# Loading the adjacency matrix by user rows: 128-partition transfers of one 32-user row for all four item groups

## The chip, the cores and the metric

The kernel runs on one core of a Trainium2 chip. The metric is the device time of one execution in microseconds (us); lower is better. The core's engines work side by side and meet at semaphores: TensorE (PE in the profile; PEld is its weight load), VectorE (DVE), ScalarE (ACT), GpSimd (POOL) and SyncE (SP). SyncE and ScalarE each issue transfers between device memory (HBM) and on-chip memory (SBUF, 128 partitions) into a queue of their own; both queues are carried by the core's 16 DMA engines. In the profile q1 is the queue that carries SyncE's transfers and q10 the one that carries ScalarE's.

## The reference

N = 10000 users, 10000 items, feature width 128, all float32:

```
g    = relu(adj @ (item_feat @ W_item.T + b_item) + layernorm(x) @ W_user.T + b_user)
x1   = x + g
xt   = layernorm(x1)
# then a mixture of experts on xt: 8 experts, two of them per user,
# each LayerNorm -> 128x512 -> GELU -> 512x128, the two weighted by a softmax of the router
out  = x1 + expert_mix(xt)
```

`adj` is a dense 10000 x 10000 matrix, 400 MB. It is read once, and that is nearly all the traffic of the kernel (479.9 MB in all).

## The kernel before

**Items.** The 9984 items that fill whole tiles are cut into four groups of 2496 consecutive items (`NG` = 4, `GI` = 2496). A group owns 32 of the 128 partitions (`BLK` = 32). The 16 items over are handled apart (`rem_nat`). The 2496 items of a group are cut into six pieces of 416 (`PIECES` = 6, `J` = 416), so a piece has 416 items of each of the four groups, 1664 in all, or 13 tiles of 128 (`KP` = 13).

**Users.** They are taken in 20 chunks of 512 (the last has 288). A chunk is 16 rows of 32 users; half of a piece covers eight of them (`HR` = 8). So there are 12 halves in a chunk, and each is loaded into one of four slots of the tensor `nat` (`NAT` = 4).

**What a half holds.** `nat[g*32 + a, slot, r, j]` is the matrix element of user 32r + a of the half and of item j of group g's piece: partition g*32 + a, eight rows r, 416 values (1664 bytes) each. DVE then transposes 32x32 blocks from `nat` into `adjT` (L994), which puts the items on the partitions. PE multiplies: eight of a piece's 13 tiles by plain float32 matmuls (L824), five by three split float32r matmuls (L832, L834, L837), for which ACT makes the high part (`adj_high`, L599) and POOL the rest (`adj_rest`, L705).

**How it was loaded.** `load_adj` (L384 to L395) issued four transfers for a half, one for each group g: 32 partitions x 8 rows x 1664 bytes, 416 KB. SyncE issued groups 0 and 1, ScalarE groups 2 and 3. Each waits for `adj_turned`, that is until DVE has transposed what the slot held four halves earlier. Each transfer adds 16 to `nat_loaded[slot]`, and DVE waits for 4 x 16 more each time the slot is filled (L993). The first piece comes by `load_first` (L397): eight transfers of ScalarE, three at once and five between its copies for the item features. For piece 1 of chunk 0 SyncE issues all groups.

**What sets the order.** Each engine's program is written out by hand. SyncE: small constants, the item features (L410, 32 partitions each), then in each chunk the six pieces of the matrix, the user rows `xin` (L432) and the 16 items over (L493) after piece 1, and the store `x_kept` after piece 2. ScalarE: at piece i it issues its share of piece i + 2, then makes `adj_high` of piece i. DVE: at each piece two transposes, and between them LayerNorm and router work of this and earlier chunks. After the last chunk comes the expert phase, which reads rows gathered by expert and holds none of the matrix; its weights are loaded into `nat` once the last half has been transposed.

Of the kernel before, what the change touches and what calls it, by code (L numbers as in the profile page):

```python
# [37 lines left out]
BLK = 32  # L38
# [4 lines left out]
def graph_moe_kernel(nc, x, adj, item_feat, W_item, b_item, W_user, b_user,  # L43
# [4 lines left out]
    NG = P // BLK  # L48
    KT = N // P
    GI = KT * BLK  # L50
# [10 lines left out]
    START_LAST = N - U_LAST  # L61
    NAT = 4
    HR = R // 2
    SPLIT = 5
    WHOLE = KP - SPLIT
    TS = 2
# [21 lines left out]
    with ExitStack() as ctx:  # L88
# [295 lines left out]
                a = n % 2 * HR  # L384
                yield n % NAT, n + 1, n // NAT + 1, a, min(a + HR, k.n // BLK)

        def load_adj(eng, k, i, ranges):

            rows = k.rows(adj)
            for s, n, _, a, b in halves(k, i):  # L390
                after(eng, adj_turned, k.c * (2 * PIECES) + (n - NAT))
                for g in ranges:
                    eng.dma_start(nat[g * BLK:(g + 1) * BLK, s, 0:b - a, :],
                                  rows[a * BLK:b * BLK, g * GI + i * J:g * GI + (i + 1) * J]
                                  .rearrange("(r a) j -> a r j", a=BLK)).then_inc(nat_loaded[s], 16)  # L395

        def load_first(eng, parts):  # L397

            rows = adj[0:U, :]
            for s, g in parts:  # L400
                eng.dma_start(nat[g * BLK:(g + 1) * BLK, s, :, :],
                              rows[s * HR * BLK:(s + 1) * HR * BLK, g * GI:g * GI + J]
                              .rearrange("(r a) j -> a r j", a=BLK)).then_inc(nat_loaded[s], 16)

        def load_features(eng, ranges, parts):

# [50 lines left out]
        def _(sp):  # L457
# [15 lines left out]
            def step(k):  # L473
                k2 = k.back(2)
                starting = k.fixed and k.c == 0
                if k.fixed and k.c == CH:

                    sp.wait_ge(adj_turned, CH * (2 * PIECES))
                    sp.dma_start(w1_raw, W1.rearrange("e d h -> d e h")).then_inc(w1_loaded, 16)
                    for e in range(E):  # L480
                        sp.dma_start(w2_raw[:, e, :].rearrange("p (c d) -> p c d", c=HC), W2[e, :, :].rearrange("(c p) d -> p c d", p=P)
                                     ).then_inc(w2_loaded, 16)
                for i in range(PIECES):
                    if k.there and not (starting and i == 0):
                        load_adj(sp, k, i, range(NG) if starting and i == 1 else (0, 1))
                    if i == 1 and k.there:
                        after(sp, x1_ready, k.c - 1)
                        xr = k.rows(x)
                        move_rows(sp, k, lambda t, t0, m: xin[0:m, k.s, t, :], lambda t, t0, m: xr[t0:t0 + m, :],
                                  (xin[:, k.s, :, :], xr.rearrange("(t p) d -> p t d", p=P) if not k.last else None),  # L490
                                  x_loaded[k.s], 16)
                        after(sp, rem_turned, k.c)
                        sp.dma_start(rem_nat[:, 0:k.n // BLK, :],  # L493
                                     k.rows(adj)[:, REM0:N].rearrange("(r a) j -> a r j", a=BLK)
                                     ).then_inc(rem_loaded, 16)
                    if i == 2 and k2.there:
                        sp.wait_ge(x1_ready, k2.c + 1)
                        o = k2.rows(x1_dram)
                        move_rows(sp, k2, lambda t, t0, m: o[t0 + (0 if t else SKIP):t0 + m, :],
                                  lambda t, t0, m: x1[(0 if t else SKIP):m, k2.s, t, :],  # L500
                                  (o.rearrange("(t p) d -> p t d", p=P) if not k2.last else None, x1[:, k2.s, :, :]),
                                  x1_stored[k2.s], 16)
# [51 lines left out]

        @block.scalar
        def _(act):
            first_parts = [(s, g) for s in range(2) for g in range(NG)]
            load_first(act, first_parts[0:3])
            act.wait_ge(wT_psum, 2)
            act.activation(wiT[:], ps_x[:, 0:D], ACT.Copy).then_inc(wT_ready, 1)  # L560
            act.activation(wuT[:], ps_x[:, D:2 * D], ACT.Copy).then_inc(wT_ready, 1)
            for q in range(NQ):
                if q % 2 == 1 and q < 10:
                    load_first(act, first_parts[3 + q // 2:4 + q // 2])

                act.wait_ge(feat_turned, q + 1)
                after(act, h_psum, q - 1)
                w = P * len(item_groups[q]) - (P - BLK) * (q == NQ - 1)
                act.activation(featT[:, q % 2, 0:w], bank[4 + q % 2][:, 0:w], ACT.Copy).then_inc(featT_ready, 1)
# [7 lines left out]
            def step(k):  # L577
                k1, k2, nxt = k.back(1), k.back(2), k.back(-1)
                for i in range(PIECES):

                    if i < PIECES - 2 and k.there:
                        load_adj(act, k, i + 2, (2, 3))
                    if i >= PIECES - 2 and nxt.there:
                        load_adj(act, nxt, i + 2 - PIECES, (2, 3))
                    if i == 0 and k1.there:

                        act.wait_ge(acc_done, k1.c + 1)
                        after(act, g_turned, k1.c)
                        act.activation(gT[:, 0:k1.n], acc[k1.s][:, 0:k1.n], ACT.Relu,  # L589
                                       bias=bu_col[:, 0:1]).then_inc(g_ready, 1)  # L590
                    if i == 0 and k2.there:

                        act.wait_ge(xn2_turned, k2.c + 1)
                        after(act, logits_psum, k2.c)
                        act.activation(xn2T[:, 0:k2.n], ps_n2[:, 0:k2.n], ACT.Copy).then_inc(xn2T_ready, 1)
                    if k.there:
                        act.wait_ge(adj_turned, k.c * (2 * PIECES) + (2 * i + 2))
                        after(act, piece_used, k.c * PIECES + i)
                        act.activation(adj_high[:, :, 0:k.n], adjT[:, i % TS, WHOLE:KP, 0:k.n], ACT.Copy  # L599
                                       ).then_inc(adj_high_ready, 1)  # L600
                    if i == 1 and k.there:

                        act.wait_ge(xn1_turned, k.c + 1)
                        after(act, acc_done, k.c)
                        act.activation(xnT[:, 0:k.n], ps_x[:, 0:k.n], ACT.Copy).then_inc(xnT_ready, 1)
# [334 lines left out]
        def _(dve):  # L940
            dve.wait_ge(first_loaded, 16 * 3)
            for q in range(NQ):
# [12 lines left out]
                turns = range(q - FIRST_TURN, KP if q == NQ - 1 else q - FIRST_TURN + 1) if q >= FIRST_TURN else ()  # L955
                for j in turns:
                    if j == 0:
                        dve.wait_ge(nat_loaded[0], 16 * NG)
                        dve.wait_ge(nat_loaded[1], 16 * NG)
                    ins = dve.transpose(adjT[:, 0, j, :], nat[:, 0:2, :, :].rearrange("p s r j -> p (s r) j")  # L960
                                        [:, :, j * BLK:(j + 1) * BLK])
            ins.then_inc(adj_turned, 2)
# [23 lines left out]
            def step(k):  # L986
                k1, k2, k3 = k.back(1), k.back(2), k.back(3)
                for i in range(PIECES):
                    if k.there and not (k.fixed and k.c == 0 and i == 0):

                        after(dve, piece_used, k.c * PIECES + (i - TS + 1))
                        for s, n, loads, a, b in halves(k, i):
                            dve.wait_ge(nat_loaded[s], (k.c * (2 * PIECES // NAT) + loads) * (16 * NG))  # L993
                            dve.transpose(adjT[:, i % TS, :, a * BLK:b * BLK].rearrange("p k (r a) -> p r k a", a=BLK),  # L994
                                          nat[:, s, 0:b - a, :].rearrange("p r (k j) -> p r k j", j=BLK)
                                          ).then_inc(adj_turned, 1)
# [287 lines left out]
```

## Time and profile before

| | |
|---|---|
| median of 3 runs | 1792.8 us (1791.37 to 1794.31) |
| the profiled execution | 1791.84 us |
| its span (first to last instruction) | 1790.1 us |
| PE busy | 1668.9 us, 93% |
| DVE / POOL / ACT busy | 1525.4 / 1233.3 / 598.5 us |
| HBM traffic | 443.84 MB read, 35.37 MB written |
| matrix transfers, 416 KB each | 468 by SyncE, 468 by ScalarE |

The span has three stretches: the item features until about 56 us, the 20 chunks of matrix work until about 1370 us, then the experts and the final sum. Busy time is a share of the whole span, so the 93% of PE mixes them; the forty slices and the stretches asked for by time separate them. The DMA share is the mean busy share of the 16 DMA engines; as two queues can have a packet each under way on an engine, it may read above 1, and a high share says that the engines have work, not that they move bytes at their best. GB/s is what they moved.

### The profile page before, as it was taken

To read this page: it belongs to the slowest core of one execution; us is meant where nothing else is said; L and a number is where in the kernel's file an instruction comes from. 1 tells how busy PE (TensorE), PEld (TensorE's weight loads), DVE (VectorE), ACT (ScalarE), POOL (GpSimd) and SP (SyncE) were. 2 spreads that over 40 slices of the span, in tenths; PEclk is the share of its full clock that TensorE was granted. 3 is DMA by queue.
4 is the path that set the end of the run, shared out by engine and by line. 5 is a ranking of instruction groups with operands and counts; after the bars stand their busy time and mean duration, and the time that the engine had idled before them with its cause. 6 is when DMAs were issued, how large, how long until landed. Compare 5 with 4: busy or idle time off the path is not lost.

```text
span 1790.1 us, 23828 instructions
## 1 busy us (share of the span) xinstructions
PE 1668.9 (93%) x6278; PEld 1059.1 (59%) x6278; DVE 1525.4 (85%) x2512; ACT 598.5 (33%) x549; POOL 1233.3 (69%) x1115
## 2 busy tenths in 40 slices
PE   5899999999999999999999999999997599999960
PEld 5555555555555555555555555555565478888850
DVE  2778898998998998998998998998988678888855
ACT  2322222222222222222222222222222288888850
POOL 0476568678678678678778768768777447787870
PEclk9999999999999999999999999999998599999995
DMA  9999999999999999999999999999976732222218
GB/s 211 298 316 325 324 314 318 325 316 326 327 304 335 318 322 329 330 310 330 328 317 325 328 317 324 332 315 316 337 224 198 181 89 83 81 83 80 83 58 349
DMA packets 346818, 479.90 MB, mean 268 GB/s; under 512 B 34233, under 2 KB 337937, under 8 KB 346001
## 3 DMA queue, kind: packets, MB, share of 16 engines
q1 hardware_dynamic: 204816, 250.33, 47.6%
q10 hardware_dynamic: 130880, 206.22, 35.1%
q0 software_dynamic: 11072, 22.76, 3.8%
q8 instruction: 23, 0.38, 0.1%
q14 instruction: 27, 0.21, 0.0%
HBM read 443.84 MB, written 35.37 MB: 268 GB/s over the span
## 4 chain that ended last, share of the span: by engine, by line
PE 63%; DVE 15%; issue 7%; POOL 7%; DMA 4%; SPq 3%; DVEq 0%; ACT 0%; POOLq 0%; ACTq 0%
PE bank L824 31%; DVE adjT L994 8%; PE bank L928 6%; PE bank L916 6%; PE bank L837 5%; PE bank L832 5%; PE bank L834 5%; POOL y_slots L776 2%; DVE xn L982 2%; POOL adj_rest L705 2%; PE bank L419 2%; SPq L410 2%; DMA y_far<-y_slots 2%; POOL expert_regions L714 2%; PE bank L425 1%
## 5 line engine op out<-in xcount | busy, mean ns | idle before, releaser
L994 DVE STREAM_TRANSPOSE adjT<-nat 128x3328 f32<-128x3328 f32 x238 | 834.3, 3544 | 87.4 <-PE bank L837 87.4
L705 POOL TENSOR_TENSOR adj_rest<-adjT,adj_high 128x512 fp32r<-128x512 f32 (+1 forms) x600 | 733.2, 1254 | 212.1 <-ACT adj_high L599 212.1
L824 PE MATMUL bank<-adjT,h_rows 128*128 128x512 f32 (+1 forms) x1920 | 832.2, 586 | 3.5 <-DVE h_rows L965 3.0
L824 PEld LDWEIGHTS bank<-adjT,h_rows 128*128 128x128 f32 x1920 | 359.5, 190 | 417.2 <-issue 402.6
L599 ACT ACTIVATE adj_high<-adjT 128x2560 fp32r<-128x2560 f32 (+1 forms) x120 | 274.9, 2291 | 799.9 <-PE bank L837 799.7
L776 POOL DMA_INDIRECT y_slots<-spare,place_now x188 | 236.0, 1255 | 100.8 <-issue 60.7
L832 PE MATMUL bank<-adj_high,h_high 128*128 128x512 f32 (+1 forms) x600 | 278.3, 464 | 0.0
L837 PE MATMUL bank<-adj_rest,h_high 128*128 128x512 f32 (+1 forms) x600 | 235.1, 392 | 4.8 <-POOL adj_rest L705 3.4
L834 PE MATMUL bank<-adj_high,h_rest 128*128 128x512 f32 (+1 forms) x600 | 231.4, 386 | 0.0
L714 POOL DMA_INDIRECT expert_regions<-rows,dest x158 | 159.0, 1006 | 41.3 <-issue 40.7
L832 PEld LDWEIGHTS bank<-adj_high,h_high 128*128 128x128 f32 x600 | 112.9, 188 | 46.6 <-issue 27.7
L834 PEld LDWEIGHTS bank<-adj_high,h_rest 128*128 128x128 f32 x600 | 112.9, 188 | 46.2 <-issue 27.0
L837 PEld LDWEIGHTS bank<-adj_rest,h_high 128*128 128x128 f32 x600 | 112.5, 188 | 36.8 <-POOL adj_rest L705 14.1
L916 PE MATMUL bank<-x_hi,w1s 128*128 128x512 f32 x376 | 130.6, 408 | 3.0 <-DVE x_lo L1209 3.0
L635 ACT ACTIVATE nat<-bank,b1s 128x512 f32<-128x512 f32 x188 | 128.1, 689 | 0.6
L928 PE MATMUL bank<-h_hi,w2s 128*128 128x512 f32 x376 | 120.8, 402 | 2.0 <-DVE h_lo L1227 2.0
L692 POOL TENSOR_TENSOR ln_var_eps<-ln_mean_var,eps 128x4 f32<-128x4 f32 (+1 forms) x60 | 12.4, 207 | 147.8 <-DVE ln_mean_var L976 147.0
L1227 DVE TENSOR_TENSOR h_lo<-nat,h_hi 128x2048 fp32r<-128x2048 f32 x47 | 107.3, 2283 | 2.9 <-ACT h_hi L641 2.9
L641 ACT ACTIVATE h_hi<-nat 128x2048 fp32r<-128x2048 f32 x47 | 90.1, 1917 | 0.0
L589 ACT ACTIVATE gT<-bank,bu_col 128x512 f32<-128x512 f32 (+1 forms) x20 | 13.6, 678 | 212.1 <-PE bank L887 200.1
L916 PEld LDWEIGHTS bank<-x_hi,w1s 128*128 128x128 f32 x376 | 71.7, 191 | 18.6 <-DVE x_lo L1209 3.6
L928 PEld LDWEIGHTS bank<-h_hi,w2s 128*128 128x128 f32 x376 | 67.2, 189 | 14.2 <-issue 2.2
(151 smaller groups left out, 1470.2 us busy)
## 6 DMA issues: line engine op xcount, KB each, us to landing
nat<-in_adj ACTq DMA_DIRECT2D x468, 416.0 KB, 7.8
nat<-in_adj SPq DMA_DIRECT2D x468, 416.0 KB, 7.6
spare<-expert_regions SPq DMA_DIRECT2D x47, 260.0 KB, 2.9
y_near<-y_slots SPq DMA_DIRECT2D x3, 1792.0 KB, 10.4
xin<-in_x SPq DMA_DIRECT2D x19, 256.0 KB, 9.0
x_kept<-x SPq DMA_DIRECT2D x19, 256.0 KB, 10.0
h_rows<-in_L_gnn_item_feat SPq DMA_DIRECT2D x12, 256.0 KB, 8.7
y_slots<-spare,place_now POOLq DMA_INDIRECT x188
```

The costliest lines, as they stand in the source:

```text
L599: act.activation(adj_high[:, :, 0:k.n], adjT[:, i % TS, WHOLE:KP, 0:k.n], ACT.Copy).then_inc(adj_high_ready, 1)
L635: act.activation(h_full[:, k.s, m, :], bank[m][:], ACT.Gelu, bias=b1s[:, k.s, m:m + 1]).then_inc(gelu_ready, 1)
L705: pool.tensor_tensor(adj_rest[:, i % TS, WHOLE + j, 0:k.n], adjT[:, i % TS, WHOLE + j, 0:k.n], adj_high[:, j, 0:k.n].bitcast(F32), ALU.sub ...
L714: pool.indirect_dma_start(out=region_dram, out_offset=bass.IndirectOffsetOnAxis(ap=dest[0:m, k.s, n * 4 + t:n * 4 + t + 1], axis=0), in_=r ...
L776: pool.indirect_dma_start(out=y_slots, out_offset=bass.IndirectOffsetOnAxis(ap=place_now[:, k.s, t:t + 1], axis=0), in_=y_rows[:, k.s, t, ...
L824: pe.matmul(acc[k.s][:, 0:k.n], h_rows[:, i * KP + j, :], adjT[:, i % TS, j, 0:k.n], start=(i == 0 and j == 0), stop=False)
L832: pe.matmul(acc[k.s][:, 0:k.n], h_high[:, i, j, :], adj_high[:, j, 0:k.n], start=False, stop=False)
L834: pe.matmul(acc[k.s][:, 0:k.n], h_rest[:, at, :], adj_high[:, j, 0:k.n], start=False, stop=False)
L837: ins = pe.matmul(acc[k.s][:, 0:k.n], h_high[:, i, j, :], adj_rest[:, i % TS, WHOLE + j, 0:k.n], start=False, stop=False)
L916: ins = pe.matmul(bank[m][:], w1s[:, k.s, w, m * P:(m + 1) * P], xp[:, k.s, :], start=(n == 0), stop=(n == 2))
L928: ins = pe.matmul(bank[5][:], w2s[:, b.s, w, m * D:(m + 1) * D], hp[:, b.s, m, :], start=(m == 0 and n == 0), stop=(m == HC - 1 and n == 2))
L994: dve.transpose(adjT[:, i % TS, :, a * BLK:b * BLK].rearrange("p k (r a) -> p r k a", a=BLK), nat[:, s, 0:b - a, :].rearrange("p r (k j) - ...
```

## The change

`load_adj` no longer issues a transfer for a group of items but one for a row r of 32 users: all 128 partitions, one row of 1664 bytes in each, 208 KB. The destination is `nat[:, s, r - a, :]`, the source is the 32 user rows seen as group x user x item (`"a (g j) -> g a j"`). A half takes eight transfers, of which SyncE issues rows 0, 2, 4, 5 and 7, ScalarE rows 1, 3 and 6. `load_first` does the same for the first piece: 16 transfers, six at once and then two at each of the five places. DVE waits for as many transfers as the half has rows.

```diff
+    SP_ROWS, ACT_ROWS = (0, 2, 4, 5, 7), (1, 3, 6)
...
-        def load_adj(eng, k, i, ranges):
+        def load_adj(eng, k, i, mine):
 
             rows = k.rows(adj)
             for s, n, _, a, b in halves(k, i):
                 after(eng, adj_turned, k.c * (2 * PIECES) + (n - NAT))
-                for g in ranges:
-                    eng.dma_start(nat[g * BLK:(g + 1) * BLK, s, 0:b - a, :],
-                                  rows[a * BLK:b * BLK, g * GI + i * J:g * GI + (i + 1) * J]
-                                  .rearrange("(r a) j -> a r j", a=BLK)).then_inc(nat_loaded[s], 16)
+                for r in range(a, b):
+                    if r % HR in mine:
+                        eng.dma_start(nat[:, s, r - a, :], rows[r * BLK:(r + 1) * BLK, 0:NG * GI]
+                                      .rearrange("a (g j) -> g a j", g=NG)[:, :, i * J:(i + 1) * J]).then_inc(nat_loaded[s], 16)
...
-            for s, g in parts:
-                eng.dma_start(nat[g * BLK:(g + 1) * BLK, s, :, :],
-                              rows[s * HR * BLK:(s + 1) * HR * BLK, g * GI:g * GI + J]
-                              .rearrange("(r a) j -> a r j", a=BLK)).then_inc(nat_loaded[s], 16)
+            for r in parts:
+                eng.dma_start(nat[:, r // HR, r % HR, :], adj[r * BLK:(r + 1) * BLK, 0:NG * GI]
+                              .rearrange("a (g j) -> g a j", g=NG)[:, :, 0:J]).then_inc(nat_loaded[r // HR], 16)
...
-                        load_adj(sp, k, i, range(NG) if starting and i == 1 else (0, 1))
+                        load_adj(sp, k, i, range(HR) if starting and i == 1 else SP_ROWS)
...
-            first_parts = [(s, g) for s in range(2) for g in range(NG)]
-            load_first(act, first_parts[0:3])
+            load_first(act, range(0, 6))
...
-                    load_first(act, first_parts[3 + q // 2:4 + q // 2])
+                    load_first(act, range(5 + q, 7 + q))
...
-                        load_adj(act, k, i + 2, (2, 3))
+                        load_adj(act, k, i + 2, ACT_ROWS)
...
-                            dve.wait_ge(nat_loaded[s], (k.c * (2 * PIECES // NAT) + loads) * (16 * NG))
+                            dve.wait_ge(nat_loaded[s], k.c * (2 * PIECES // NAT) * (16 * HR) + loads * (16 * (b - a)))
```

Written as lists (step in elements, count), outermost first, the two sides of one transfer were, before: destination (13312, 32), (416, 8), (1, 416) and source (10000, 32), (320000, 8), (1, 416). They are now: destination (13312, 128), (1, 1), (1, 416) and source (2496, 4), (10000, 32), (1, 416).

On SyncE's queue the beginning of the program stood so before (the item features' last transfers, then piece 1 of chunk 0, the user rows and the 16 items over, then the rest of chunk 0 and what chunk 1 loads ahead of its own user rows):

```order
15 L410 DMA h_rows<-in_L_gnn_item_feat 32x10x128 x4
16 L414 DMA h_rows<-in_L_gnn_item_feat 32x128
17 L393 DMA nat<-in_adj 32x8x416 x8
18 L432 DMA xin<-in_x 128x4x128
19 L493 DMA rem_nat<-in_adj 32x16x32
20 L393 DMA nat<-in_adj 32x8x416 x24
```

and it stands so now:

```order
15 L409 DMA h_rows<-in_L_gnn_item_feat 32x10x128 x4
16 L413 DMA h_rows<-in_L_gnn_item_feat 32x128
17 L395 DMA nat<-in_adj 128x1x416 x16
18 L431 DMA xin<-in_x 128x4x128
19 L492 DMA rem_nat<-in_adj 32x16x32
20 L395 DMA nat<-in_adj 128x1x416 x60
```

So `xin` of chunk 0 stands behind 16 matrix transfers in the place of eight, and six pieces take 60 issues of SyncE in the place of 24.

On ScalarE's queue, at the end of the features and the first pieces of chunk 0, before:

```order
18 L574 ACTIVATE h_high<-h_rows 128x640 x6
19 L393 DMA nat<-in_adj 32x8x416 x4
20 L599 ACTIVATE adj_high<-adjT 128x2560
21 L393 DMA nat<-in_adj 32x8x416 x4
22 L599 ACTIVATE adj_high<-adjT 128x2560
```

and now:

```order
18 L572 ACTIVATE h_high<-h_rows 128x640 x6
19 L395 DMA nat<-in_adj 128x1x416 x6
20 L597 ACTIVATE adj_high<-adjT 128x2560
21 L395 DMA nat<-in_adj 128x1x416 x6
22 L597 ACTIVATE adj_high<-adjT 128x2560
```

Six issues stand ahead of each `adj_high` in the place of four. PE, DVE and POOL have the same instructions in the same order.

## Rows read from the trace of the kernel before

**Rows 1.** The page: busy digits of PE and DMA, and GB/s, forty slices.
```profile
PE   5899999999999999999999999999997599999960
DMA  9999999999999999999999999999976732222218
GB/s 211 298 316 325 324 314 318 325 316 326 327 304 335 318 322 329 330 310 330 328 317 325 328 317 324 332 315 316 337 224 198 181 89 83 81 83 80 83 58 349
```

**Rows 2.** Stretches: bounds, length, busy PE, PEld, DVE, ACT, POOL, PEclk, DMA share, GB/s.
```profile
0.00:60.00 60.00, 37.99 (x245) 34.27 (x246) 21.78 (x36) 19.30 (x31) 2.46 (x21) 0.90 1.11 211
533.50:600.20 66.70, 66.35 (x223) 37.83 (x222) 61.56 (x100) 15.57 (x9) 49.80 (x46) 1.00 1.01 322
0.00:1353.80 1353.80, 1326.76 (x4570) 777.61 (x4570) 1200.60 (x1835) 318.94 (x205) 952.26 (x878) 0.99 1.01 314
1353.80:1790.10 436.30, 342.13 (x1710) 281.53 (x1708) 324.82 (x678) 279.53 (x344) 281.06 (x238) 0.88 0.41 124
```

**Rows 3.** Chain of waits in order of time: start us, us, what.
```profile
326.32 7.06 PE bank L824 x16
...
393.02 7.06 PE bank L824 x16
```

**Rows 4.** Waits, whole span: who waited, for whom: us, times, longest us.
```profile
ACT adj_high L599 <- PE bank L837: 799.7, 100, 12.3
...
DVE adjT L994 <- PE bank L837: 87.4, 49, 4.0
...
PE bank L803 <- DMA h_rows<-in_L_gnn_item_feat: 10.7, 3, 5.9
...
DVE ln_stats L970 <- DMA xin<-in_x: 9.3, 3, 5.5
```

**Rows 5.** Waits of SyncE's queue.
```profile
SPq L393 <- DVE adjT L994: 1020.5, 230, 8.7
```

**Rows 6.** DMA issues: transfer, queue, count, KB each, us to landing.
```profile
nat<-in_adj ACTq DMA_DIRECT2D x468, 416.0 KB, 7.8
nat<-in_adj SPq DMA_DIRECT2D x468, 416.0 KB, 7.6
...
nat<-in_adj SPq DMA_DIRECT2D x12, 52.0 KB, 6.4
nat<-in_adj ACTq DMA_DIRECT2D x12, 52.0 KB, 6.7
```

**Rows 7.** Line L393: ns min/median/max of one issue, first and last start; landing.
```profile
L393 SPq DMA_DIRECT2D nat<-in_adj x480: 311/317/2203, 39.1 to 1347.0; - x160
...
DMA to landing us min/median/max: 3.9/7.6/17.8
```

**Rows 8.** Stretches, columns as in group 2: the fastest 5 us found in a chunk.
```profile
560.00:565.00 5.00, 5.00 (x19) 2.79 (x18) 4.71 (x2) 2.34 (x1) 4.60 (x6) 1.00 1.05 393
```

**Rows 9.** DMA view of 430 to 440 us in forty slices of 0.25 us.
```profile
DMA  9999999999999999999999999999999999999999
GB/s 439 366 366 380 253 206 233 253 213 226 206 233 266 280 266 226 206 226 233 226 273 220 233 220 339 386 380 379 300 220 220 233 360 373 393 413 386 446 379 340
```

**Rows 10.** Timeline of SyncE's queue, start: start us, us, line, transfer, count.
```profile
5.74 0.95 SPq L470 DMA_DIRECT2D wr_sb<-in_L_ffn_Wr  x1
...
28.33 9.84 SPq L410 DMA_DIRECT2D h_rows<-in_L_gnn_item_feat  x5
...
39.10 5.25 SPq L393 DMA_DIRECT2D nat<-in_adj  x8
44.39 1.97 SPq L432 DMA_DIRECT2D xin<-in_x  x1
```

**Rows 11.** Timeline of DVE and PE, start: what [idle before it <- releaser].
```profile
36.12 1.11 PE L803 MATMUL bank<-ident,h_rows 128*128 128x128 f32 x4 [5.87 <-DMA h_rows<-in_L_gnn_item_feat]
...
61.74 0.87 DVE L970 BATCH_NORM_STATS2 ln_stats<-xin 128x6 f32<-128x128 f32 x4 [5.51 <-DMA xin<-in_x]
...
74.24 0.66 PE L419 MATMUL bank<-ident,xn 128*128 128x128 f32 x4 [1.34 <-DVE xn L982]
```

More of the change, by code:

```diff
@@ L391, in load_adj @@
                 after(eng, adj_turned, k.c * (2 * PIECES) + (n - NAT))
-                for g in ranges:
-                    eng.dma_start(nat[g * BLK:(g + 1) * BLK, s, 0:b - a, :],
-                                  rows[a * BLK:b * BLK, g * GI + i * J:g * GI + (i + 1) * J]
-                                  .rearrange("(r a) j -> a r j", a=BLK)).then_inc(nat_loaded[s], 16)
+                for r in range(a, b):
+                    if r % HR in mine:
+                        eng.dma_start(nat[:, s, r - a, :], rows[r * BLK:(r + 1) * BLK, 0:NG * GI]
+                                      .rearrange("a (g j) -> g a j", g=NG)[:, :, i * J:(i + 1) * J]).then_inc(nat_loaded[s], 16)
         def load_first(eng, parts):
-            rows = adj[0:U, :]
-            for s, g in parts:
-                eng.dma_start(nat[g * BLK:(g + 1) * BLK, s, :, :],
-                              rows[s * HR * BLK:(s + 1) * HR * BLK, g * GI:g * GI + J]
-                              .rearrange("(r a) j -> a r j", a=BLK)).then_inc(nat_loaded[s], 16)
+            for r in parts:
+                eng.dma_start(nat[:, r // HR, r % HR, :], adj[r * BLK:(r + 1) * BLK, 0:NG * GI]
+                              .rearrange("a (g j) -> g a j", g=NG)[:, :, 0:J]).then_inc(nat_loaded[r // HR], 16)
         def load_features(eng, ranges, parts):
@@ L581, in step @@
                     if i < PIECES - 2 and k.there:
-                        load_adj(act, k, i + 2, (2, 3))
+                        load_adj(act, k, i + 2, ACT_ROWS)
                     if i >= PIECES - 2 and nxt.there:
-                        load_adj(act, nxt, i + 2 - PIECES, (2, 3))
+                        load_adj(act, nxt, i + 2 - PIECES, ACT_ROWS)
                     if i == 0 and k1.there:
@@ L957, in _ @@
                     if j == 0:
-                        dve.wait_ge(nat_loaded[0], 16 * NG)
-                        dve.wait_ge(nat_loaded[1], 16 * NG)
+                        dve.wait_ge(nat_loaded[0], 16 * HR)
+                        dve.wait_ge(nat_loaded[1], 16 * HR)
                     ins = dve.transpose(adjT[:, 0, j, :], nat[:, 0:2, :, :].rearrange("p s r j -> p (s r) j")
```

## The prediction

> **What bounds the kernel now.** I read the forty slices first [rows 1]. PE and DMA both show 9 from the fourth slice to the thirtieth, so either may be the bound. The stretches asked for by time decide it [rows 2]: in one chunk of 66.70 us PE is busy 66.35 us, DVE 61.56, POOL 49.80, ACT 15.57. The chunk period is 66.7 us: like pieces of two neighbouring chunks start at 326.32 and 393.02 us in the chain of waits [rows 3]. The waits agree [rows 4]: ACT and DVE wait for PE (799.7 and 87.4 us), nobody waits for a matrix transfer, and the only waits for data are at the start, 10.7 us for item features and 9.3 us for user rows. SyncE's queue waits 1020.5 us for DVE to free a slot [rows 5]. So PE sets the pace and the transfers are early: a slot is filled again over four halves, 22 us, and a transfer lands after 7.6 us in the median, 17.8 at most [rows 7].
>
> But the margin in bandwidth is small. A chunk needs 9984 x 512 x 4 bytes = 20.4 MB of matrix in 66.7 us, 307 GB/s; with the rest the chunk moves 322 GB/s [rows 2]. The fastest 5 us that I found move 393 GB/s [rows 8]. With all 16 engines there is some 20% to spare. With half of them there is none, and the DMA engines take PE's place as the bound.
>
> **The change, part by part.** *Bytes and packets.* Unchanged: the runs are 1664 bytes long before and after, 32 x 8 = 256 of them in a transfer before, 128 now, twice as many transfers. PE, DVE and POOL run the same instructions. In steady state a gain is not there to be had: PE is busy 66.35 of 66.70 us.
>
> *Issues.* SyncE issues 60 in a chunk for 24. At the 0.317 us median [rows 7] that is 19 us; at the longest issue of a small transfer near the start, 0.95 us [rows 10], it is 57 us, still under 66.7. ScalarE goes from 24 to 36 issues, +4 us at 0.32, and has 66.7 - 15.6 us free. It issues one more transfer per half ahead of `adj_high`, and `adj_high` waits about 8 us for PE anyway (799.7 us over 100 times [rows 4]). Price of the issues: nothing while the 22 us of slot time cover it; where an issue is held up as the features' are (9.84 us for five, 1.97 each [rows 10]) it would be 60 x 1.97 = 118 us a chunk and SyncE would be the bound. I keep that as an end.
>
> *The wait count.* DVE waits for 8 x 16 for 4 x 16, with nothing else moved behind it. Where the transfers are late, everything stands behind this wait: DVE's LayerNorm and router work, ACT's `adj_high`, POOL, PE.
>
> *How a transfer is divided.* This decides. A transfer must be split over the DMA engines. Every large one before has an outermost count of 32 or 128 on both sides, which sixteen divides. Now the destination's outermost count is 128 but the source's is four (the groups), with 32 users inside it, as the lists in the section on the change show. If the split is made along the outermost dimension of both sides, the largest number of shares is four: one engine takes one group. No row of before shows such a transfer, so both ends stand: 16 engines, and four. If each transfer uses four, and always the same four, twelve idle and the matrix comes in at a quarter of the rate.
>
> The Trainium skill states such a rule ("DMA: Bandwidth & Descriptors", "Why a DMA increments its semaphore by 16 and not by 1"): the number of engines is the largest one up to 16 that divides the slowest dimension of both patterns that isn't 1, and a SyncE or ScalarE transfer takes the lowest-numbered ones, so both queues would meet on the same four. By that rule it is four; no run here shows it yet.
>
> *The sum with four engines.* Matrix bytes: 936 transfers of 416 KB and 24 of 52 KB [rows 6], 400.0 MB, or 100.0 MB for each of four engines. Rate of one engine: 393 / 16 = 24.6 GB/s in the best 5 us [rows 8], 446 / 16 = 27.9 in the best quarter microsecond and 206 / 16 = 12.9 in slices where the engines are just as busy [rows 9], 322 / 16 = 20.1 in a whole chunk, where PE's demand caps it [rows 2]. The low slices come while sixteen engines compete; with four, that should go. I take 25, next to the best 5 us: 100.0 MB / 25 GB/s = 4000 us. The other traffic until the last matrix transfer is 314 GB/s x 1353.8 us - 400 = 25 MB [rows 2], over all 16 engines 1.57 MB each; at the 211 / 16 = 13.2 GB/s of the first 60 us, which are mostly its short rows, 119 us more on each of the four. The last matrix transfers start at 1347 us [rows 7] and land by about 1353.8 (6.4 to 6.7 us [rows 6]); what follows, the last piece, the experts and the final sum, is 436.3 us [rows 2] and stays. With 1.7 us outside the span: 4000 + 119 + 436 + 2 = 4557, **4560 us**. Ends: at 27.9 GB/s 3584 + 119 + 438 = 4141; at 20.1 4975 + 119 + 438 = 5532. The upper end is unlikely, as 20.1 is what PE asked for and not what the engines could do; I set this case's own range to 4150 to 5200. Compute stays hidden: a chunk of transfers would take about 210 us, and PE's 66.35 us, even at TensorE's 1.2 GHz in the place of 2.4, would be 133.
>
> The Trainium skill ("DMA: Bandwidth & Descriptors", "Specifications") gives about 27 GiB/s for an engine, 29 GB/s; with it the matrix would take 3450 us and the whole about 4010, while the best slices here show 27.9.
>
> **The rivals.**
>
> *All sixteen engines still share each transfer.* Then the matrix is early as before. For it: all four groups together are 128 rows of equal length on both sides, which can be cut 16 ways if the split looks inside the outer dimension. Against it: that cut has to cross the four groups of the source, and no transfer before asks for that. The steady state keeps its 66.7 us and the sum is the profiled 1791.8 plus what the start does. (a) Nothing: the extra issues overlap the features: 1792 us. (b) Slower by the start: the user rows stand behind eight more matrix issues, 8 x 0.66 = 5.2 us [rows 10]; DVE already waits 5.51 us for them at 61.74 us and PE 1.34 us at 74.24 [rows 11], so up to 5 us arrive at PE: 1796 us. It decides as soon as landing follows issue and not the backlog of bytes. (c) Faster: in the slices [rows 9] the rate swings between 206 and 446 GB/s at the same busy share. If the cause is that a transfer into only 32 partitions is slow, full-width ones end that; the features then land sooner and PE's 5.87 us wait at 36.12 us [rows 11] shrinks, with part of the wait for user rows: 1786 us. This is the case on the other side.
>
> *Something in between.* The two queues take different fours, so that eight engines work: at 5/8 of the bytes on SyncE's four, 62.5 MB / 25 GB/s = 2500 + 119 + 438 = 3060 us; or issue becomes the bound at 1.97 us: 118 x 19.6 + 438 = about 2750 us.
>
> **How the numbers follow.** Four engines 0.70, since a common boundary of both lists is the simplest division and the only one that no row before had to go beyond; something in between 0.05; all sixteen 0.25, of which no change 0.12, slower by the start 0.06, faster 0.07. A measurement of this kernel can tell 0.2%, 3.6 us. Slower: 0.70 + 0.05 + 0.06 = 0.81; same 0.12; faster 0.07. The likeliest case's own range, 4150 to 5200 us, holds some 0.6 of all; to leave out no more than 0.2 it has to take in the cluster at the time of before as well, so the range is 1788 to 5200 us.
>
> **What would show it.** Four engines: the DMA share falls to about 0.25 or a little over (four busy of sixteen) and the rate to 95 to 110 GB/s in every slice of the matrix stretch; DVE's transposes wait for the matrix transfers, thousands of microseconds in all; PE is busy under 40% of the span with its busy time little changed at a full clock; a matrix transfer takes tens of microseconds to land, since halves queue behind each other; SyncE's wait for a free slot hardly shrinks, as DVE now lags for want of data. The 436 us after the last load are unchanged. Sixteen engines: 66.7 us a chunk and the DMA share at 1.0, then only the first 75 us differ. The rate of one engine is the weakest term: each GB/s is worth 160 us. The forecast is wrong altogether if the profile shows over 300 GB/s in the chunks.

## The result, and the profile after

The changed kernel takes **4499.8 us** (median of 4 runs, 4498.1 to 4501.6) against 1793.6 for the kernel before (4 runs, 1791.4 to 1796.3). The ratio is 2.509, 95% interval 2.504 to 2.513.

The page of the changed kernel: the span, the busy times, and the digits and rates in forty slices of about 112 us.

```profile
span 4498.0 us, 25898 instructions
PE 2038.0 (45%) x6278; PEld 1178.3 (26%) x6278; DVE 1447.6 (32%) x2512; ACT 600.1 (13%) x549; POOL 1228.9 (27%) x1115
...
PE   4444444334434443443344344434534443455994
...
PEclk7777667667666776676667676666766666676997
DMA  4222222222222222222222222222222222225224
GB/s 124 101 103 101 104 101 107 101 107 102 107 102 106 102 106 105 103 106 103 107 102 108 103 106 103 106 106 103 106 103 107 102 107 103 106 106 154 83 81 179
...
HBM read 443.84 MB, written 35.37 MB: 107 GB/s over the span
```

Read it beside [rows 1]. HBM read and written are to the byte what they were, and so are the instructions of PE and POOL. But the rate is flat at 101 to 108 GB/s where it was 298 to 337, and the DMA digit is 2 where it was 9. A slice of 112 us averages over much, so here are 10 us (1100 to 1110 us, slices of 0.25 us) in which the profile shows matrix transfers alone:

```profile
DMA  2222222222222222222222222222222222222222
GB/s 106 100 100 100 100 106 100 100 100 100 100 100 106 93 106 100 100 100 100 106 93 107 100 100 106 93 106 100 100 100 100 100 100 106 100 100 100 100 100 100
```

Share and rate are as low and as flat here, with no gap and no burst. That fits a few engines that are always busy and others that never are. It doesn't prove it: sixteen engines that are each busy a quarter of the time would give the same digits. Only the end (the last four slices, experts and final sum) looks as before.

Stretches of it, columns as in group 2:

```profile
1000.00:2000.00 1000.00, 413.91 (x1081) 214.39 (x1081) 280.44 (x493) 75.51 (x44) 239.16 (x217) 0.69 0.28 104
...
4066.00:4498.00 432.00, 336.98 (x1670) 277.43 (x1668) 317.85 (x648) 280.05 (x343) 270.47 (x225) 0.87 0.40 125
```

The share of 0.28 over sixteen engines is 4.5 engines' worth. By the theory that is four full ones and, for the rest, the other transfers, which use all sixteen.

The waits, all engines and SyncE's queue (who waited, for whom, us, times, longest):

```profile
ACT adj_high L597 <- issue: 2993.5, 95, 41.7
DVE adjT L992 <- DMA nat<-in_adj: 2315.4, 193, 21.0
...
PE bank L822 <- DVE adjT L992: 1778.5, 98, 23.7
...
DVE ln_stats L968 <- DMA xin<-in_x: 541.8, 20, 31.5
```

```profile
SPq L395 <- DVE adjT L992: 55.5, 33, 3.4
```

Before, DVE never waited for a matrix transfer, and this queue waited 1020.5 us for DVE to free a slot [rows 5]. Now DVE waits 2315 us for the matrix and another 542 us for the user rows, which stand in SyncE's queue behind matrix transfers, and PE waits behind DVE. SyncE hardly waits for slots, and the next view shows why. It gives a line's issues: ns shortest/median/longest, first and last start.

```profile
L395 SPq DMA_DIRECT2D nat<-in_adj x1172: 521/3058/9117, 55.0 to 4058.0; - x196
L395 ACTq DMA_DIRECT2D nat<-in_adj x690: 536/540/8407, 81.0 to 4040.4; - x173
```

One issue of SyncE takes 3.06 us in the median where it took 0.317 [rows 7]. ScalarE's issues of the same transfers take 0.540 us in the median and up to 8.4. The chain of waits accordingly puts 68% of the span on it:

```profile
SPq L395 68%; DMA nat<-in_adj 12%; POOL y_slots L774 4%; SPq L431 2%; DVE adjT L992 2%; SPq L409 1%; SPq L492 1%; DMA y_far<-y_slots 1%; POOL expert_regions L712 0%; PE bank L926 0%; DMA spare<-expert_regions 0%; PE bank L914 0%; DMA y_slots<-spare,place_now 0%; PE bank L822 0%; SPq L434 0%
```

By this line alone one could say that issuing is the bound, and that the change has too many transfers. That is the rival the experiments had to tell apart.

### The profile page after: what moved, and what is told of

Same layout as the page of the kernel before. It is cut to its first block, busy times and chain, and to the rows that moved or that the text cites. A ratio compares the mean times of both kernels' runs of the same rounds, so it can differ in the third digit from the quotient of the medians.

```text
span 4498.0 us, 25898 instructions
## 1 busy us (share of the span) xinstructions
PE 2038.0 (45%) x6278; PEld 1178.3 (26%) x6278; DVE 1447.6 (32%) x2512; ACT 600.1 (13%) x549; POOL 1228.9 (27%) x1115
## 2 busy tenths in 40 slices
DMA packets 338999, 480.11 MB, mean 107 GB/s; under 512 B 26384, under 2 KB 330088, under 8 KB 338152
## 4 chain that ended last, share of the span: by engine, by line
SPq 73%; DMA 13%; issue 5%; POOL 4%; DVE 3%; PE 1%; POOLq 0%; DVEq 0%; ACT 0%; ACTq 0%
SPq L395 68%; DMA nat<-in_adj 12%; POOL y_slots L774 4%; SPq L431 2%; DVE adjT L992 2%; SPq L409 1%; SPq L492 1%; DMA y_far<-y_slots 1%; POOL expert_regions L712 0%; PE bank L926 0%; DMA spare<-expert_regions 0%; PE bank L914 0%; DMA y_slots<-spare,place_now 0%; PE bank L822 0%; SPq L434 0%
## 5 line engine op out<-in xcount | busy, mean ns | idle before, releaser
L822 PE MATMUL bank<-adjT,h_rows 128*128 128x512 f32 (+1 forms) x1920 | 1053.8, 712 | 1781.4 <-DVE adjT L992 1778.5
L992 DVE STREAM_TRANSPOSE adjT<-nat 128x3328 f32<-128x3328 f32 x238 | 845.9, 3562 | 2315.5 <-DMA nat<-in_adj 2315.4
L822 PEld LDWEIGHTS bank<-adjT,h_rows 128*128 128x128 f32 x1920 | 440.8, 237 | 2346.8 <-DVE adjT L992 1724.9
L597 ACT ACTIVATE adj_high<-adjT 128x2560 fp32r<-128x2560 f32 (+1 forms) x120 | 274.8, 2290 | 3107.3 <-issue 2993.5
L835 PE MATMUL bank<-adj_rest,h_high 128*128 128x512 f32 (+1 forms) x600 | 285.0, 475 | 444.0 <-POOL adj_rest L703 441.6
L830 PE MATMUL bank<-adj_high,h_high 128*128 128x512 f32 (+1 forms) x600 | 302.1, 503 | 97.3 <-ACT adj_high L597 71.3
L835 PEld LDWEIGHTS bank<-adj_rest,h_high 128*128 128x128 f32 x600 | 126.7, 211 | 563.7 <-POOL adj_rest L703 551.5
L832 PE MATMUL bank<-adj_high,h_rest 128*128 128x512 f32 (+1 forms) x600 | 260.7, 434 | 0.0
L968 DVE BATCH_NORM_STATS2 ln_stats<-xin 128x6 f32<-128x128 f32 (+1 forms) x79 | 17.2, 281 | 541.8 <-DMA xin<-in_x 541.8
L830 PEld LDWEIGHTS bank<-adj_high,h_high 128*128 128x128 f32 x600 | 132.8, 221 | 151.7 <-ACT adj_high L597 92.6
L832 PEld LDWEIGHTS bank<-adj_high,h_rest 128*128 128x128 f32 x600 | 132.1, 220 | 46.3 <-issue 19.7
```

Source lines behind the costliest of these rows:

```text
L822: pe.matmul(acc[k.s][:, 0:k.n], h_rows[:, i * KP + j, :], adjT[:, i % TS, j, 0:k.n], start=(i == 0 and j == 0), stop=False)
L830: pe.matmul(acc[k.s][:, 0:k.n], h_high[:, i, j, :], adj_high[:, j, 0:k.n], start=False, stop=False)
L832: pe.matmul(acc[k.s][:, 0:k.n], h_rest[:, at, :], adj_high[:, j, 0:k.n], start=False, stop=False)
L835: ins = pe.matmul(acc[k.s][:, 0:k.n], h_high[:, i, j, :], adj_rest[:, i % TS, WHOLE + j, 0:k.n], start=False, stop=False)
```

## The experiments

The theory: a transfer is divided over as many DMA engines as divide the outermost counts of both its sides, here 4 and 128, and both queues meet on the same four. The rivals: transfers one row deep in 128 partitions (or of 208 KB) are slow in themselves (width), or SyncE's long issues are the cause (issue).

### One word changed: users outermost

```diff
-                                      .rearrange("a (g j) -> g a j", g=NG)[:, :, i * J:(i + 1) * J]).then_inc(nat_loaded[s], 16)
+                                      .rearrange("a (g j) -> a g j", g=NG)[:, :, i * J:(i + 1) * J]).then_inc(nat_loaded[s], 16)
```

(and the same in `load_first`)

> The kernel after, with one change: the source of each matrix transfer is walked user x group x item in place of group x user x item, so its outermost count is 32 and no longer 4. Size (208 KB), number of transfers, who issues them, 128 partitions of one row and run length stay. The elements land in other partitions than the computation needs, so the output is not the reference's; all instructions run as in the kernel after. Division theory (a transfer runs on as many DMA engines as divide the outermost counts of both sides; 4 and 128 give four): all sixteen again, 66.7 us a chunk, DMA share near 1.0, 1785 to 1797 us. Width rival (transfers of one row in 128 partitions, or of 208 KB, are slow in themselves): stays near 4500 us. Issue rival (SyncE's 3.06 us median for an issue is the cause and not the effect): 60 x 3.06 = 184 us a chunk, over 4000 us. Against before it also tells what the start does: 1796 if the user rows come later by eight more issues, 1786 if full-width transfers free the features.

Measured: 1780.3 us (5 runs), ratio to before 0.9933, interval 0.992 to 0.9947. The page's DMA digits, a stretch and the issues:

```profile
DMA  9999998998999999999999999999966722222218
```

```profile
1000.00:1300.00 300.00, 300.00 (x1007) 173.44 (x1006) 273.91 (x446) 69.29 (x39) 230.76 (x210) 1.00 0.92 319
```

```profile
L395 SPq DMA_DIRECT2D nat<-in_adj x1172: 534/539/1572, 37.9 to 1337.5; - x196
```

The transfers have the same size, number, width and issuer, and yet PE is busy in all of the 300 us and the rate is 319 GB/s. Width falls, and issuing 60 transfers a chunk is no bound in itself. Nor does an issue with the groups outermost cost 3.06 us: ScalarE's took 0.540 in the median with that very list. The 3.06 us are then SyncE being held while its transfers are worked off, the effect and not the cause; the runs below bear that out. The time is under the expected 1785 to 1797 us, 5.7 us under the fast case of 1786; this miss is taken up below.

### Before's transfers with an outermost count of four

The other way round: before's transfers (32 partitions x 8 rows, 416 KB, two a queue and half) with nothing but the source's grouping changed.

```diff
-                                  rows[a * BLK:b * BLK, g * GI + i * J:g * GI + (i + 1) * J]
-                                  .rearrange("(r a) j -> a r j", a=BLK)).then_inc(nat_loaded[s], 16)
+                                  rows[a * BLK:b * BLK, :][g * 8 * (b - a):(g + 1) * 8 * (b - a), 0:NG * GI]
+                                  .rearrange("(a r) (g j) -> g a r j", r=b - a, g=NG)[:, :, :, i * J:(i + 1) * J]).then_inc(nat_loaded[s], 16)
```

(and the same in `load_first`)

> The kernel before, with one change: each matrix transfer reads 64 users of all four item groups in place of 256 users of one group, so the outermost count of its source is 4 and not 32. Still 32 partitions x 8 rows x 1664 bytes, 416 KB, two transfers of each queue for a half (the elements land in other places, so the output is not the reference's). Division theory: four engines, about 4500 us, with before's number and size of transfers. Width rival: nothing of width or size has changed, near 1793 us. Issue rival: at most 24 x 3.06 = 73 us a chunk, near 1900 us.

Measured: 4489.3 us (2 runs), ratio 2.501. The same stretch and the issues:

```profile
1000.00:1300.00 300.00, 138.54 (x314) 68.22 (x313) 89.89 (x172) 20.68 (x12) 70.64 (x66) 0.71 0.28 105
```

```profile
L393 SPq DMA_DIRECT2D nat<-in_adj x480: 632/8108/14916, 55.8 to 4048.0; - x160
```

Share and rate are those of the changed kernel, with half as many transfers of twice the size. An issue is now held 8.11 us in the median, so the hold is no fixed price of an issue. The shortest issue is 0.632 us where before's shortest was 0.311 [rows 7], at the same size and the same destination. Together with the run before, this isolates the outermost count of the source from both sides.

### Eight

```diff
-                        eng.dma_start(nat[:, s, r - a, :], rows[r * BLK:(r + 1) * BLK, 0:NG * GI]
-                                      .rearrange("a (g j) -> g a j", g=NG)[:, :, i * J:(i + 1) * J]).then_inc(nat_loaded[s], 16)
+                        eng.dma_start(nat[:, s, r - a, :], rows[r * BLK:r * BLK + 16, 0:NG * GI]
+                                      .rearrange("a (g j) -> g a j", g=8)[:, :, i * 166:i * 166 + J]).then_inc(nat_loaded[s], 16)
```

(and the same in `load_first`)

> The kernel after, with an outermost count of 8 in the source: eight column groups of 1248 and the first 16 of the 32 users, the same number of runs of 1664 bytes (other matrix elements than the reference needs, so the output differs). Division theory: eight engines, 50 MB each at the 25.35 GB/s that the kernel after shows, 1972 + 119 for the other traffic + 434 for what follows = about 2525 us, DMA share about 0.5. Width rival and issue rival: about 4500 us.

Measured: 2563.6 us (2 runs), ratio 1.431, 1.5% over the expected 2525. What makes the 1.5% is not shown.

```profile
1000.00:1300.00 300.00, 214.07 (x638) 117.38 (x636) 155.50 (x258) 44.37 (x26) 139.98 (x126) 0.85 0.54 201
```

### Two

Each transfer is cut in two, one for groups 0 and 1, one for groups 2 and 3.

```diff
                     if r % HR in mine:
-                        eng.dma_start(nat[:, s, r - a, :], rows[r * BLK:(r + 1) * BLK, 0:NG * GI]
-                                      .rearrange("a (g j) -> g a j", g=NG)[:, :, i * J:(i + 1) * J]).then_inc(nat_loaded[s], 16)
+                        for g in (0, 2):
+                            eng.dma_start(nat[g * BLK:(g + 2) * BLK, s, r - a, :], rows[r * BLK:(r + 1) * BLK, g * GI:(g + 2) * GI]
+                                          .rearrange("a (g j) -> g a j", g=2)[:, :, i * J:(i + 1) * J]).then_inc(nat_loaded[s], 16)
```

(and the same in `load_first`; DVE's waits count 32 for each row in the place of 16)

> The kernel after, each transfer cut in two: groups 0 and 1 into partitions 0 to 63, groups 2 and 3 into 64 to 127, so the outermost count of a source is 2, with 104 KB and twice as many transfers. Division theory, if every transfer takes the same lowest engines: two engines, 200 MB each, 7890 + 119 + 434 = about 8440 us, DMA share about 0.14. If the two engines were chosen anew for each transfer: near 4500 us or under. Width rival: not slower than 4500 us. Issue rival: 120 x 3.06 = 367 us a chunk, about 7600 us.

Measured: 8475.6 us (2 runs), ratio 4.73; expected 8440.

```profile
1000.00:1300.00 300.00, 74.74 (x163) 37.99 (x164) 49.25 (x89) 9.83 (x5) 35.65 (x32) 0.60 0.13 51
```

Two, four and eight engines give 51, 104 and 201 GB/s at shares of 0.13, 0.27 to 0.28 and 0.54, some 25 to 26 GB/s for each engine. These rates hold the other traffic too, which uses all sixteen; in the 10 us of the changed kernel with matrix transfers alone, most slices read 100 GB/s, 25 for each of four. The transfers of groups 2 and 3 use the same two engines as those of groups 0 and 1, else the rate would have been 104: the engines are not chosen anew for each transfer.

The pages also count the shares of a transfer without any rate, in the packets under 512 bytes. In order: the changed kernel, users outermost, eight, the kernel before, before's transfers with four.

```profile
DMA packets 338999, 480.11 MB, mean 107 GB/s; under 512 B 26384, under 2 KB 330088, under 8 KB 338152
DMA packets 361536, 480.20 MB, mean 270 GB/s; under 512 B 48921, under 2 KB 352625, under 8 KB 360689
DMA packets 346512, 480.14 MB, mean 188 GB/s; under 512 B 33897, under 2 KB 337601, under 8 KB 345665
DMA packets 346818, 479.90 MB, mean 268 GB/s; under 512 B 34233, under 2 KB 337937, under 8 KB 346001
DMA packets 335297, 479.85 MB, mean 107 GB/s; under 512 B 22712, under 2 KB 326416, under 8 KB 334480
```

The changed kernel has 1878 matrix transfers (1172 and 690 of L395, 16 of the first piece). With the users outermost there are 48921 - 26384 = 22537 small packets more, and 1878 x 12 = 22536; with eight 7513 more, and 1878 x 4 = 7512. The kernel before has 960 and 34233 - 22712 = 11521 more than with four, and 960 x 12 = 11520. With two there are twice the transfers and 26384 small packets again. So a transfer has one small packet more for every engine more that the theory gives it, in all six kernels. That leaves no room for sixteen engines at a quarter of their time.

Two things about the rule stay untested. Only the source's outermost count was varied. And all counts are powers of two, so that "the largest number that divides both" and "the smaller of the two, at most sixteen" would give the same.

### All matrix transfers from SyncE

```diff
-    SP_ROWS, ACT_ROWS = (0, 2, 4, 5, 7), (1, 3, 6)
+    SP_ROWS, ACT_ROWS = range(8), ()
```

> The kernel after, with all eight rows of a half issued by SyncE (only the first piece is still ScalarE's). Division theory with both queues on the same four engines: those four were already full, so the time stays at 4450 to 4600 us and the rate near 105 GB/s. If the two queues use different fours, eight engines shared the work and now four have it: the DMA share falls to half and the time grows where an engine was over half full. Issue rival: 96 x 3.06 = 294 us a chunk, about 6200 us.

Measured: 4496.6 us (2 runs), ratio 2.510. In 1000 to 1300 us:

```profile
1000.00:1300.00 300.00, 117.57 (x333) 63.00 (x331) 94.44 (x158) 20.24 (x11) 70.43 (x64) 0.69 0.27 104
```

```profile
L395 SPq DMA_DIRECT2D nat<-in_adj x1862: 524/1862/3898, 54.7 to 4056.0; - x187
```

One queue alone gives the same rate, share and time as two. So both queues share the same four engines, and the split of five to three is worth nothing here. The issue rival wanted 6200 us and falls once more: SyncE alone is held 1.86 us for a transfer. That goes by what its queue moves. In some 4000 us SyncE's queue moves all 400 MB of the matrix here, five eighths of it in the changed kernel and half with before's transfers. That makes 2.1, 3.4 and 8.5 us for one transfer (an estimate); the medians are 1.86, 3.06 and 8.11.

### Could the 12 us of the first experiment be had with the right data?

With the users outermost the kernel was 12 us faster than before, but in that order the data lie in partitions that the 32x32 transposes cannot use. I tried to get the gain at the start, in transfers of before's shape, by having each queue write its own groups. Parts of the features and of the first matrix piece go to ScalarE (groups 2 and 3), the others to SyncE:

```diff
-            load_features(sp, range(NG), range(1, len(FEAT_PARTS)))
+            for n in range(1, len(FEAT_PARTS)):
+                load_features(sp, (0, 1), (n,))
+                if n < 5:
+                    load_first(sp, [((n - 1) // 2, (n - 1) % 2)])
...
-            load_first(act, first_parts[0:3])
+            load_features(act, (2, 3), (0, 1))
...
-                if q % 2 == 1 and q < 10:
-                    load_first(act, first_parts[3 + q // 2:4 + q // 2])
+                if q % 2 == 1 and q < 8:
+                    load_features(act, (2, 3), (2 + q // 2,))
+                    load_first(act, [(q // 4, 2 + q // 2 % 2)])
```

> The kernel before with another start, nothing else: SyncE issues the item features and the first matrix piece of groups 0 and 1, ScalarE those of groups 2 and 3, part by part, in the place of all features from SyncE and the first piece from ScalarE. Bytes, shapes (32 partitions, sixteen engines) and counts stay. Theory: the users_outer run gained at the start because transfers into 32 partitions that run alone use the DMA engines badly (206 GB/s at a full busy share); two queues that always write different groups should land the features sooner, take most of the 5.9 us wait for them and end 3 to 10 us earlier. Rival: the start is bound by the small runs (512 bytes) and the issues, then nothing changes, and ScalarE's issues delay its copies, 0 to 5 us slower.

Measured: 1796.3 us (8 runs), ratio 1.0019, interval 1.0006 to 1.0031: rather 0.2% slower, where 3 to 10 us less were expected. The profile is of its longest run (1799.6 us). The stretches 20 to 40 and 40 to 60 us of before, then of this run:

```profile
20.00:40.00 20.00, 14.13 (x105) 13.95 (x105) 6.56 (x10) 4.95 (x9) 0.00 (x0) 0.87 1.17 224
40.00:60.00 20.00, 17.05 (x115) 14.38 (x114) 14.51 (x25) 10.84 (x17) 0.00 (x0) 0.84 1.12 214
```

```profile
20.00:40.00 20.00, 15.72 (x102) 15.39 (x103) 4.84 (x7) 5.58 (x10) 0.00 (x0) 0.75 1.14 283
40.00:60.00 20.00, 8.68 (x57) 8.47 (x57) 7.29 (x12) 2.56 (x5) 0.00 (x0) 0.66 0.74 152
```

The rate did rise from 224 to 283 GB/s, as the theory said, but only there. From 40 to 60 us it is 152 for 214, and over the first 60 us together 209 for 211: nothing was gained. PE's waits for item features are gone, and two others take their place (first 110 us):

```profile
ACT adjT L572 <- issue: 14.8, 3, 6.5
...
DVE adjT L963 <- DMA nat<-in_adj: 12.3, 1, 12.3
```

ScalarE's issues between its copies take up to 6.1 us, and the copies of the features stand behind them. The first matrix piece, now last in both queues, makes DVE wait 12.3 us.

In the second version the user rows go ahead of piece 1's matrix as well:

```diff
+                    if starting and i == 1:
+                        sp.dma_start(xin[:, 0, :, :], x[0:U, :].rearrange("(t p) d -> p t d", p=P)).then_inc(x_loaded[0], 16)
                     if k.there and not (starting and i == 0):
```

> As the run before it, and the user rows of chunk 0 are issued ahead of the eight matrix transfers of piece 1 in the place of behind them. DVE waited 5.5 us for these rows and PE 1.3 us behind that; expected 1 to 4 us less than the run before it, or nothing if PE waits for the matrix of piece 1 in their place.

Measured: 1794.8 us (12 runs), ratio 1.0015, interval 1.0006 to 1.0024. It is 1.5 us less than the version before in the medians, within the runs' scatter; it does not beat the kernel before either. No version with the reference's output that beats it was found.

## Why the prediction was right, and where its steps missed

The stated range, 1788 to 5200 us, reaches from the kernel before to past the likeliest case and would have held nearly any outcome. What was put to the test is the likeliest case: four engines, 4560 us forecast for 4499.8 measured.

**The division.** Forecast with 0.70, and shown from both sides: the outermost count of the source alone moves the time from 4500 to 1780 us in the changed kernel and from 1793 to 4489 in the one before. The Trainium skill ("DMA: Bandwidth & Descriptors", "Why a DMA increments its semaphore by 16 and not by 1") states this division and the choice of the lowest-numbered engines; by that rule, the runs with 2, 4, 8 and 32 agree (2, 4, 8 and 16 engines by the packet counts). Which engines they are no run shows, only that they are the same for both queues and for all transfers.

**The sum.** The last wait of DVE for a matrix transfer ends at 4068.6 us (timeline of DVE, the last two transposes that waited for data):

```profile
4053.22 4.39 DVE L992 STREAM_TRANSPOSE adjT<-nat 128x3328 f32<-128x3328 f32 x2 [10.94 <-DMA nat<-in_adj]
4068.64 4.14 DVE L992 STREAM_TRANSPOSE adjT<-nat 128x3328 f32<-128x3328 f32 x2 [6.53 <-DMA nat<-in_adj]
```

The sum had 4000 + 119 = 4119 us there, 1.2% too much. The total doesn't say which of the two terms is off. If the 119 us for the other traffic hold, the matrix took 3950 us, 100.0 MB / 3950 us = 25.3 GB/s for an engine; if 25 GB/s hold, the other traffic took 69 us. The 10 us of matrix transfers alone read 1.01 MB, some 25.2 GB/s for an engine. By that estimate the matrix took about 3970 us and some 100 are left for the rest, so that both terms were a little high. No run measured the 119 us apart. What follows took 4498.0 - 4068.6 = 429 us for 436, and the part outside the span 1.8 us for 1.7. Choosing the best 5 us [rows 8] over the chunk's average [rows 2] was the step that set the size: 20.1 GB/s would have given 5532 us. The Trainium skill's figure for an engine ("DMA: Bandwidth & Descriptors", "Specifications"), 27 GiB/s or 29 GB/s, gave about 4010 us for the whole; the measured 25.2 decides.

**Signs of the profile that missed.** Three of those the prediction named did not come out, and one could not be read: the profile gives no landing time for these transfers ("tens of microseconds").
- "Its busy time little changed at a full clock": PE's busy time went from 1668.9 to 2038.0 us, and the granted clock in the matrix stretch from 1.00 to 0.69. TensorE's two levels are 2.4 and 1.2 GHz, so it ran a good part of each chunk at the lower one, after waits of up to 23.7 us for DVE. It cost nothing, because data came later still: with before's transfers and a count of four PE was busy 2214 us, in 4489 us.
- "PE is busy under 40%" was 45%, for the same reason.
- "SyncE's wait for a free slot hardly shrinks": it fell from 1020.5 to 55.5 us. I had a held-up issue only as a bound of its own, at 1.97 us each, and left out that SyncE would be held by the four engines' backlog. The time stands under the issues now, 68% of the chain. ScalarE's `adj_high`, too, stood behind its own engine's issues, which the prediction had free of charge: the 2993.5 us are time in which ScalarE waited for nothing that the profile shows, and in one such wait of 31.52 us five issues took 17.17.

DVE's waits (2315 us), the rate (101 to 108 GB/s for 95 to 110), the share (0.28 for "0.25 or a little over") and the end (429 us for 436) came out. The user rows were priced for sixteen engines alone; with four, DVE waited 541.8 us for them. And of before's 9.3 us of waits for user rows, which the prediction put at the start, 3.8 stand in later chunks.

**The rival with sixteen engines** could be read from the users-outermost run, and there the working missed twice. It forecast 1792, 1796 or 1786 us; measured were 1780. First, the start: the matrix work of a like piece stands at 254.30 us there and at 259.89 before, 5.6 us earlier. The user rows did not come late although their issue did. Second, "in steady state a gain is not there to be had": the same piece fifteen chunks later stands at 1250.71 in the place of 1262.02.

Chain of waits, before and then users outermost:

```profile
259.89 7.06 PE bank L824 x16
...
336.84 0.66 PE bank L419 x4
...
1262.02 7.06 PE bank L824 x16
```

```profile
254.30 7.06 PE bank L822 x16
...
331.21 0.44 PE bank L418 x4
...
1250.71 7.06 PE bank L822 x16
```

That is 66.81 us a chunk against 66.43 in the mean. The 5.6 us of the start and the 5.7 of these fifteen chunks make up the 11.3 us by which the two spans differ. "PE is busy 66.35 of 66.70" hid a wait. PE multiplies as long in both, but its four transposes of `xn` behind the first piece take 0.66 us in the chain before and 0.44 here. The waits of PEld, PE's weight load, name what it stood behind (259.9 to 1250 us, before and then users outermost):

```profile
PEld bank L824 <- DVE adjT L994: 5.2, 6, 1.4
PEld bank L837 <- POOL adj_rest L705: 4.5, 13, 0.7
PEld bank L419 <- DVE xn L982: 4.0, 14, 0.4
```

```profile
PEld bank L418 <- DVE xn L980: 0.2, 1, 0.2
```

These waits overlap in part with multiplying, so that only part of them reaches PE. Before, then, DVE is a little late in nearly every chunk. The timeline shows where it loses time: of three tiny instructions of its router work in a chunk, mostly two take 1.2 us, where all take under 0.2 with the users outermost. Here is the last of them with the POOL instructions `adj_rest` next to it, before and then users outermost:

```profile
382.54 3.73 POOL L705 TENSOR_TENSOR adj_rest<-adjT,adj_high 128x512 fp32r<-128x512 f32 x3 [3.54 <-ACT adj_high L599]
...
383.86 1.20 DVE L1095 COPY rows<-pick_w 128x8 f32<-128x8 f32 x1
```

```profile
310.66 0.18 DVE L1093 COPY rows<-pick_w 128x8 f32<-128x8 f32 x1
...
311.27 1.28 POOL L703 TENSOR_TENSOR adj_rest<-adjT,adj_high 128x512 fp32r<-128x512 f32 x1 [4.42 <-ACT adj_high L597]
```

In the kernel before, 33 of the 60 instructions `mask`, `pick_w` and this copy take over 0.9 us, and all 33 run while POOL is in an `adj_rest`, whose single ones take 1.25 us (so do 15 of the 27 short ones). With the users outermost two do, both beside an `adj_rest`; 57 of the 58 short ones run while POOL is in none. Two long ones a chunk match the 2 us by which DVE starts `xn` later behind PE's piece (7.39 us for 5.44 in the chunks of the chain above). The second version with another start, also with transfers into 32 partitions, has 32 long ones and 66.8 us a chunk.

So the 0.4 us a chunk go with how DVE's and POOL's work falls together in time. The width of the transfers doesn't make DVE's instructions long by itself: the first copy of before, at 249.18 us, took 0.17 us, just ahead of POOL's `adj_rest` at 249.41, and the chunk from 259.89 us to the piece at 326.32 [rows 3] still took 66.43. What moves the two together from then on, and keeps them apart with the users outermost (one profile), stays open.

## What to carry to other kernels

Look at the outermost count of every transfer's lists (here it was the source's), in the order in which the lists are walked and not in the order of the tensor: a small number there (groups, halves, heads) can leave most DMA engines idle, however wide and regular the transfer is. In the profile this is a flat low DMA share with a flat rate, in round fractions of the sixteen; the count of small packets tells it from engines that idle in turn. Long issues on a queue, and a chain of waits that runs through them, can then mean that the issuer is held by the backlog, not that issuing is dear; give the transfers another size or all to one queue, and see whether the hold changes with it.

A busy share of 99% of the engine that sets the pace doesn't mean that nothing can be gained: look also at its weight loads' waits.

## What the runs showed of the hardware that I had not expected

- The engine that issues is held while its transfers are worked off: 3.06 us in the median for a 208 KB transfer of SyncE and 8.11 us for a 416 KB one while four engines carried them, 0.54 us for a 208 KB transfer when sixteen did. Before's transfers took 0.317 us [rows 7]; the longer 0.54 comes with a source and a destination of unlike shape, one row deep. One row deep is not needed for it: before's transfers with only the source regrouped took 0.632 us at the least, for 0.311.
- One engine's rate hardly depends on how many work: 25 to 26 GB/s, the other traffic included, in the stretches at two, four and eight engines. With sixteen, the kernel before reached 24.6 in its best 5 us.
- A transfer on sixteen engines has twelve packets under 512 bytes more than one on four, to within one packet in 22537; the page's count of them gives the number of engines that share a transfer.
- Small DVE instructions (`mask`, `pick_w` and the copy behind them) that take 0.17 us alone took up to 1.27 us while POOL was in an `adj_rest` of 1.25 us: 33 of 60 in the kernel before, 2 of 60 with the users outermost.
